# Probabilities scaled per head in the first attention layer, and the V Wo product ahead of the query projection in the second

## What was changed

In the first layer the reciprocal of the four row sums becomes two, one for each head of the unit. The first stands right behind the low part of the query on VectorE. GpSimd scales the probabilities head by head, and `rs_ready`, `pn_ready` and `pc_ready` count two for each unit. In the second layer the V Wo product stands ahead of the query projection on TensorE, and its split into high and low ahead of the query's on ScalarE and VectorE. No arithmetic changes.

```diff
 attn_pool
-                    pool.wait_ge(L.rs_ready, u + 1)
-                    r = rs[:, par, :]
-                    p4 = probs[:, par, :, :]
...
-                    scaled(p4[:, :, 0:256], p4[:, :, 0:256], 256).then_inc(L.pn_ready, 1)
-                    pool.tensor_tensor(pctx[:, par, :, :, :].rearrange("p q h k -> p h q k"),
...
+                    for h in range(2):
+                        pool.wait_ge(L.rs_ready, u * 2 + (h + 1))
+                        p2 = probs[:, par, 2 * h:2 * h + 2, :]
+                        r2 = rs[:, par, 2 * h:2 * h + 2].unsqueeze(2)
+                        pool.tensor_tensor(p2[:, :, 0:256], p2[:, :, 0:256], r2.to_broadcast([P, 2, 256]), ALU.mult)\
+                            .then_inc(L.pn_ready, 1)
+                        pool.tensor_tensor(pctx[:, par, :, h, :], p2[:, :, 256:320], r2.to_broadcast([P, 2, CTX]), ALU.mult)\
+                            .then_inc(L.pc_ready, 1)
 attn_pe
-                pe.wait_ge(L.pn_ready if js[0] == 0 else L.pc_ready, v + 1)
+                pe.wait_ge(L.pn_ready if js[0] == 0 else L.pc_ready, v * 2 + 2)
 attn_dve
+                def inverse_sum(h):
+                    if not exists(u, UNITS):
+                        return
+                    dve.wait_ge(L.exp_done, u * 4 + (2 * h + 2))
+                    wait(dve, L.pc_ready, u * 2 - 2)
+                    dve.reciprocal(rs[:, par, 2 * h:2 * h + 2], sm[:, par, 2 * h:2 * h + 2]).then_inc(L.rs_ready, 1)
...
                         .then_inc(L.q_lo, 1)
+                inverse_sum(0)
                 if even and exists(n - 1, NB):
...
-                if exists(u, UNITS):
-                    dve.wait_ge(L.exp_done, (u + 1) * 4)
-                    wait(dve, L.pc_ready, u - 1)
-                    dve.reciprocal(rs[:, par, :], sm[:, par, :]).then_inc(L.rs_ready, 1)
+                inverse_sum(1)
 attn1_pe (the same block, moved from behind the transposes of pn1)
+                if exists(w, UNITS):
...
+                    three(pe, o_bank[0][:, :], [x[:, h % 2, bp * P:(bp + 1) * P] for x in vT],
+                          [x[:, h, :] for x in wo_s], True, True).then_inc(L.vw_mm, 1)
+
                 if exists(k, UNITS):
                     gk, head = (g, s % 4) if s < 4 else (g + 1, s - 4)
 attn1_act (moved from the end of the slot)
+                if exists(w, UNITS):
...
+                        ins = act.copy(hi, o_bank[0][rows, :])
+                    ins.then_inc(L.vw_hi, 1)
                 if exists(k, UNITS):
                     head, half = s % 4, (s // 4 + 1) % 2
 attn1_dve (moved from behind the low part of pT1)
+                if exists(w, UNITS):
...
+                        ins = dve.tensor_tensor(lo, o_bank[0][rows, :], hi.bitcast(F32), ALU.subtract)
+                    ins.then_inc(L.vw_lo, 1)
                 if exists(k, UNITS):
                     head, half = s % 4, (s // 4 + 1) % 2
```

More of the change, by code:

```diff
@@ L422, in slot @@
                 if exists(u, UNITS):
-                    pool.wait_ge(L.rs_ready, u + 1)
-                    r = rs[:, par, :]
-                    p4 = probs[:, par, :, :]
-                    def scaled(dst, src, n):
-                        return pool.tensor_tensor(dst, src, r.unsqueeze(2).to_broadcast([P, 4, n]), ALU.mult)
-                    scaled(p4[:, :, 0:256], p4[:, :, 0:256], 256).then_inc(L.pn_ready, 1)
-                    pool.tensor_tensor(pctx[:, par, :, :, :].rearrange("p q h k -> p h q k"),
-                                       p4[:, :, 256:320].rearrange("p (h q) k -> p h q k", h=2),
-                                       r.rearrange("p (h q) -> p h q", h=2).unsqueeze(3).to_broadcast([P, 2, 2, CTX]),
-                                       ALU.mult).then_inc(L.pc_ready, 1)
+                    for h in range(2):
[6 more added lines that the diff above has]
+                            .then_inc(L.pc_ready, 1)
                 query_norm_pool(pool, L, g, s)
@@ L921, in slot @@
                     mm.then_inc(L.vt_mm, 1)
+                if exists(w, UNITS):
+                    gw = g + 1 if s == 7 else g
+                    bp, h = (s + 1) % 8 // 4, (s + 1) % 4
+                    pe.wait_ge(L.vt_lo, gw + 1)
+                    pe.wait_ge(L.o_conv, gw * HPG + (h + 1))
+                    wait(pe, L.vw_lo, w)
+                    three(pe, o_bank[0][:, :], [x[:, h % 2, bp * P:(bp + 1) * P] for x in vT],
+                          [x[:, h, :] for x in wo_s], True, True).then_inc(L.vw_mm, 1)
                 if exists(k, UNITS):
@@ L945, in slot @@
                     mm.then_inc(L.t_mm, 1)
[L947 to L954, removed]
                 if exists(t, UNITS):
@@ L1016, in slot @@
                     ins.then_inc(L.vt_hi, 1)
+                if exists(w, UNITS):
+                    bp = (s + 1) % 8 // 4
+                    gw = g + 1 if s == 7 else g
+                    act.wait_ge(L.vw_mm, w + 1)
+                    wait(act, L.d_mm, gw * 8 + (4 * bp - 4))
+                    for rows, (hi, _) in vw_parts(vw, s):
+                        ins = act.copy(hi, o_bank[0][rows, :])
+                    ins.then_inc(L.vw_hi, 1)
                 if exists(k, UNITS):
@@ L1038, in slot @@
                     act.copy(wo_s[0][:, h, :], raw_o[:, h % 2, :]).then_inc(L.wo_hi, 1)
[L1039 to L1046, removed]
             run_slots(act, slot)
@@ L1093, in slot @@
                     ins.then_inc(L.vt_lo, 1)
+                if exists(w, UNITS):
+                    dve.wait_ge(L.vw_hi, w + 1)
+                    for rows, (hi, lo) in vw_parts(vw, s):
+                        ins = dve.tensor_tensor(lo, o_bank[0][rows, :], hi.bitcast(F32), ALU.subtract)
+                    ins.then_inc(L.vw_lo, 1)
                 if exists(k, UNITS):
@@ L1111, in slot @@
                     dve.tensor_tensor(lo, t_bank[1 - par][:, 0:256], hi.bitcast(F32), ALU.subtract).then_inc(L.t_lo, 1)
[L1112 to L1116, removed]
                 if exists(t, UNITS):
```

## What the kernel has to compute

```python
q = rms_norm((latents @ Wq).reshape(...), q_norm_w)      # 32 heads
k = rms_norm((kv @ Wk).reshape(...), k_norm_w)           # 8 groups
v = (kv @ Wv).reshape(...)
scores = q @ k^T / sqrt(128)
probs = softmax(scores)
out = (probs @ v).reshape(bsz, q_len, 32 * 128)
return out @ Wo
...
x = x + tanh(g_xattn[0]) * xattn0(layernorm(x), ctx)
x = x + tanh(g_ffn[0]) * mixture_of_expert_biases(layernorm(x))
x = x + tanh(g_xattn[1]) * xattn1(layernorm(x), ctx, mask)
x = x + tanh(g_ffn[1]) * mxfp4_linear(layernorm(x))
```

## The kernel as it stood

| what | us |
|---|---|
| time, median of 3 runs (1521.27 to 1525.52) | 1524.61 |
| the profiled execution, its own time | 1526.21 |
| its span, first to last instruction | 1524.2 |
| TensorE busy in the span | 1376.0 (90%) |
| VectorE / ScalarE / GpSimd busy | 991.1 / 853.3 / 842.9 |
| first layer, 80 to 860 us of the span: TensorE busy in 780.00 | 753.48 |
| second layer, 1000 to 1480 us: TensorE busy in 480.00 | 448.30 |

### Profiler output for the unedited kernel

How to read it: one execution, slowest core, us unless ns; L and a number is a source line. 1 busy time by engine, 2 the same in 40 slices (tenths; PEclk the granted TensorE clock), 3 DMA queues, 4 the chain that set the end, 5 groups by cost and what they waited for, 6 DMA issues and landing times.

```text
span 1524.2 us, 25661 instructions
## 1 busy us (share of the span) xinstructions
PE 1376.0 (90%) x7558; PEld 1151.4 (76%) x7560; DVE 991.1 (65%) x2325; ACT 853.3 (56%) x2233; POOL 842.9 (55%) x914
## 2 busy tenths in 40 slices
PE   5789999999999999999999865799999999999736
PEld 4678888888888888888888652478888888888622
DVE  5256555565655655666555659657777777787776
ACT  3365565565565656555556522267677777777500
POOL 5375475575564654754753427266666666665233
PEclk9899999999999999999999996899999999999855
DMA  3010010010100100100100002011211211210001
GB/s 119 8 49 22 1 57 15 4 51 14 34 28 7 45 24 0 48 21 0 69 14 2 0 15 76 8 56 36 70 34 34 69 34 37 66 35 20 1 0 55
DMA packets 27379, 48.66 MB, mean 32 GB/s; under 512 B 3841, under 2 KB 3969, under 8 KB 27330
## 3 DMA queue, kind: packets, MB, share of 16 engines
q1 hardware_dynamic: 27330, 48.06, 9.9%
HBM read 45.95 MB, written 2.10 MB: 32 GB/s over the span
## 4 chain that ended last, share of the span: by engine, by line
PE 63%; DVE 11%; ACT 8%; POOL 7%; issue 6%; DMA 1%; DVEq 0%; ACTq 0%; SPq 0%; POOLq 0%
PE q_bank L277 8%; PE q_bank L279 8%; PE q_bank L278 7%; PE d_bank L277 5%; PE d_bank L279 5%; PE d_bank L278 5%; PE s_bank L892 3%; POOL probs L428 3%; PE o_bank L277 3%; PE o_bank L279 3%; PE o_bank L278 3%; PE t_bank L487 2%; ACT sq L309 2%; ACT probs L619 2%; PE t_bank L318 2%
## 5 line engine op out<-in xcount | busy, mean ns | idle before, releaser
L428 POOL TENSOR_TENSOR probs<-probs,rs 128x1024 f32<-128x1024 f32 x64 | 121.3, 1895 | 278.5 <-DVE rs L759 278.5
L619 ACT ACTIVATE probs<-s_bank,nb,rq 128x320 f32<-128x320 f32 x256 | 156.8, 620 | 150.6 <-DVE nb L710 150.6
L277 PE MATMUL q_bank<-xT_lo,wq_hi 128*128 128x512 f32 x480 | 199.6, 416 | 5.9 <-DVE vc_lo L784 4.5
L279 PE MATMUL q_bank<-xT_hi,wq_hi 128*128 128x512 f32 x480 | 190.9, 398 | 0.0
L278 PE MATMUL q_bank<-xT_hi,wq_lo 128*128 128x512 f32 x480 | 190.1, 396 | 0.0
L293 POOL TENSOR_TENSOR rq<-rq_var,mhalf 128x8 f32<-128x8 f32 x64 | 106.5, 1663 | 115.3 <-DVE rq_var L326 115.3
L736 DVE TENSOR_TENSOR qT_lo<-q_bank,qT_hi 128x512 fp32r<-128x512 f32 x60 | 41.5, 692 | 173.2 <-ACT sq L309 173.2
L309 ACT ACTIVATE sq<-q_bank 64x512 f32<-64x512 f32 x240 | 142.5, 594 | 7.5 <-PE t_bank L318 4.6
L301 POOL TENSOR_TENSOR sq<-sq 128x512 f32<-128x512 f32 x64 | 82.7, 1292 | 81.0 <-ACT sq L309 80.2
L1115 DVE TENSOR_TENSOR vw_lo<-o_bank,vw_hi 64x512 fp32r<-64x512 f32 x128 | 88.2, 689 | 48.8 <-ACT vw_hi L1045 47.9
L706 DVE TENSOR_REDUCE nmx<-s_bank 128x1 f32<-128x320 f32 x256 | 113.0, 482 | 2.0
(11 more groups left out here) (284 smaller groups left out, 4198.1 us busy)
## 6 DMA issues: line engine op xcount, KB each, us to landing
raw_a<-in_wq SPq DMA_DIRECT2D x64, 256.0 KB, 2.6
raw_a<-in_wkv SPq DMA_DIRECT2D x32, 256.0 KB, 2.7
raw_o<-in_wo SPq DMA_DIRECT2D x32, 256.0 KB, 2.7
raw_o<-in_wo SPq DMA_DIRECT2D x8, 512.0 KB, 4.0
raw_a<-in_wo SPq DMA_DIRECT2D x8, 512.0 KB, 3.5
xs<-in_x SPq DMA_DIRECT2D x8, 256.0 KB, 5.4
out<-xs SPq DMA_DIRECT2D x8, 256.0 KB, 2.0
rows_in<-in_fw SPq DMA_DIRECT2D x1, 1024.0 KB, 5.8
```

The costliest lines, as they stand in the source:

```text
L277: pe.matmul(dst, lhs[0], rhs[1], start=start, stop=False)
L279: return pe.matmul(dst, lhs[0], rhs[0], start=False, stop=stop)
L428: return pool.tensor_tensor(dst, src, r.unsqueeze(2).to_broadcast([P, 4, n]), ALU.mult)
L619: act.activation(probs[:, par, j, 0:320], s_bank[j % 2][:, 0:320], ACT.Exp, bias=nb[:, par, j:j + 1], scale=rq[:, head, tile:tile + 1], ac ...
```

## A guess before measuring

The prediction took TensorE to set the time in both attention stages, its waits being what could be won. From 1524.6 us it took 14 us (first layer) and 5 us (second): about 1505 us, between 1495 and 1519 us.

## Measured

New time over old: 0.9773, so faster.

| what | before | after |
|---|---|---|
| time, median | 1522.94 (4 runs, 1519.38 to 1525.52) | 1488.45 (4 runs, 1487.62 to 1489.11) |
| ratio after / before | | 0.9773, 95% interval 0.9752 to 0.9795 |
| span of the profiled execution | 1524.2 | 1486.7 |
| first to last accumulation, first layer | 798.9 | 776.5 |
| first to last accumulation, second layer | 435.0 | 418.8 |

What follows compares the result with a forecast made beforehand.

Steps and rivals of the forecast that it cites:

- 14 us from the first layer: First layer, TensorE's wait for the scaled probabilities: 14 us of its 19.0 us in 22 waits would be saved.
- 5 us from the second: Second layer, TensorE's waits for V Wo's low part (4.4 us) and scaled probabilities (4.3 us): 5 of 8.7 us saved.
- estimated 1.05 us for 512 columns: First layer, GpSimd scaling after the last exponential: 1.05 us for the remaining 512 columns, 0.85 us less than before.
- The 5 us held back: First layer: the part of the 19.0 us wait beyond 14 us, not counted because TensorE would meet some next wait sooner.
- TensorE sets the time in both stages, and what can be won there is its listed waits.: Both attention stages: TensorE's instructions stand nearly back to back, so only its waiting time, 19.0 and 8.7 us, can be won.
- Slower through a queue behind the V Wo evacuation: Second layer, ScalarE and VectorE: query evacuation and exponentials delayed 0.4 us in 64 slots, 26 us, about 1536 us; slower 0.07.

## Looking back

### Why the prediction was right in its direction and wrong in its size

The forecast was 1505 us, 14 us from the first layer and 5 us from the second. Measured were 1488.45 us against 1522.94 us, below the 1495 us at which the range began. Both terms were too small.

**Main cause of the gain.** The larger part comes from the first layer, where one head is scaled before the other head's exponentials are done, so that 1.04 us and not 1.90 us of GpSimd work stand between the last reciprocal and TensorE's transposes; with this part alone the kernel took 1501.66 us, 21.9 us less. The smaller part comes from the second layer, where the V Wo product and its split into high and low run ahead of the query's; with this part alone the kernel took 1513.14 us, 10.4 us less. Together that is 32.3 of the 34.5 us. In the profiled executions, from the first to the last accumulation into the residual, the first layer became 22.4 us shorter and the second 16.2 us, 2.6 us of these through a higher granted clock at its end.

**First layer: "14 us of the 19.0, since TensorE will meet some next wait sooner".** The mechanism was right and the estimated 1.05 us for 512 columns measured 1.04. The 5 us held back were a mistake: nothing came back. Between the first and the last accumulation TensorE's wait for the scaled probabilities fell from 17.4 to 1.7 us and its wait for the low part of Wo from 2.2 to 0.3 us. TensorE's whole idle time there fell by 17.5 us. The other 4.9 us of the 22.4 stand in no list of waits: the same matmuls (4386 and 4383 in the trace) were shown busy for 767.65 us before and 762.71 us after. That the early start does it, and not the smaller pieces, was shown for the last group, where no query projection is left: with both reciprocals late in VectorE's stream a slot took 10.64 us, against 10.16 before and 9.29 after. In the groups ahead of it that kernel took 104.4 us a group (105.6 before, 103.3 after), but the first head still led by 0.80 us there, so the two are not separated.

**"TensorE sets the time in both stages, and what can be won there is its listed waits."** This is the step that failed, in the first layer by the 4.9 us above and in the second layer altogether. The waits that I counted in the second layer came to 8.7 us, of which I took 5; the layer gained 16.2 us, while those same waits hardly changed (8.7 to 7.8 us). About 7.1 of the 8.7 us stood in the last group, and only 1.7 us in the seven groups ahead of it, which gained 9.05 us. There are two reasons.

First, the layer's last group (its last eight accumulations, behind the last query projection) is another regime: VectorE, not TensorE, sets its full slots. I read one slot of the middle and the sum of TensorE's waits. In the last group VectorE stood still 1.06 us for the exponentials and then 0.39 us for the high part; the slot fell from 7.05 to 5.5 us. Three runs show it. With a second PSUM bank and nothing else, which takes away TensorE's wait of up to 1.05 us, the slot stayed at 7.05 us. With that bank and the split moved ahead, so that the low part runs in the gap, and TensorE's order still the old one, it fell to 5.49 us. With TensorE and ScalarE in the new order but the low part late, it took 6.56 us. The granted clock did not set these slots: they took 7.04 to 7.05 us at clocks from 0.52 to 0.76, and 5.48 to 5.54 us at clocks from 0.69 to 1.00. This regime gave 4.6 us. Of the 7.2 us by which the last group became shorter, 2.6 us lie behind its full slots, nearly all in the last two, which ran at a granted clock of 0.50 before and 1.00 after; the same second layer, run with the first layer of before, ended at 0.50 as well, so I don't count them to the order.

Second, a busy TensorE is not one that runs at its pace. In 60 us of the steady part, the groups ahead of the last, before (length, busy time of PE, of its weight loads, of DVE, ACT and POOL with instructions, granted clock, DMA share, GB/s):

```profile
1090.00:1150.00 60.00, 59.76 (x334) 50.40 (x332) 46.45 (x119) 42.54 (x106) 40.42 (x42) 1.00 0.14 44
```

and after:

```profile
1070.00:1130.00 60.00, 60.00 (x344) 51.63 (x343) 46.82 (x124) 43.03 (x108) 41.66 (x43) 1.00 0.16 48
```

TensorE's busy share rose from 99.6% to 100%, which would allow 0.24 us in 60; the group became 2.2% shorter (56.87 to 55.64 us), 9.05 us over seven groups. Over one whole group (1028.40 to 1085.27 us before, 1007.10 to 1062.74 us after) the same 319 or 320 matmuls were shown busy for 56.63 us before and 55.64 us after, both at a granted clock of 1.00, so 0.99 of the 1.23 us came off what is shown as work. A matmul of 512 columns is shown 0.39 us long and followed by the next after 0.23 us, so by these two numbers a wait of up to 0.16 us leaves no gap in the row. The weight loads of the group took 48.02 and 47.95 us, nearly the same; in 60 us they took 50.40 us before and 51.63 us after, 2.4% more, and so followed the real pace. The Trainium skill, Perfetto Trace Analysis, section Identifying the Most-Contended Engine, says that matmul busy time is a poor measure of how close TensorE is to its roofline, since its instructions are pipelined, and that the busy share of the weight loads is one to use instead; these two rows agree.

**Slower through a queue behind the V Wo evacuation.** The forecast's way to a slower end was that the query's evacuation, now behind the product's, comes later. No such cost shows: the group became 1.23 us shorter, and in the steady groups ScalarE's wait for TensorE's query projection grew from 48.7 to 74.6 us, and VectorE's wait ahead of the query's low part from 9.5 to 57.4 us, so both are there early and TensorE's projection comes last.

**What stays open.** In the steady groups the 1.23 us a group were not put down to one engine's order, and which waits hid in the busy time is not shown. With the split alone moved ahead the group took 60.5 us, with TensorE and ScalarE in the new order and the low part left late 78.7 us: with one bank the places on TensorE and VectorE must move together. A second bank is free in the last group only, so the two couldn't be parted in the steady groups. The two parts alone add up to 32.3 of the 34.5 us; whether the rest is the higher clock at the end of the changed kernel, 2.6 us in the one execution that was profiled, is not shown either.

### What to carry to other kernels

Where a transfer of work between engines ends in one large operation, cut it where its inputs come in parts and let the early part run in idle time; its worth is the time taken off the last part (0.86 us a slot here), and only slots that wait for it pay. Before summing the waits of the engine that looks full, look at each regime of the stage, the last group above all, and at the gaps in the in-order stream of its helpers: work that stands behind two waits in a row (1.06 and 0.39 us) can fill the first of them. With one buffer, move the producer and the one who empties it together, since moving one side alone made the kernel 34.6 us and 163.5 us slower than before in two of the runs.

### What the runs showed that I had not expected

- Removing a listed wait of TensorE can be worth nothing: a second bank took away up to 1.05 us in each of three slots, and they stayed at 7.04 to 7.05 us. The Trainium skill, Perfetto Trace Analysis, section Matmuls, advises to rotate independent matmul groups through different PSUM banks. No gain came of it here (1523.86 against 1523.58 us), because VectorE, which empties the bank, set the slot.
- One late block of 1.38 us a slot made the steady groups 23 us longer each (55.64 to 78.7 us), twice its own length times eight: TensorE's front then waits for VectorE's end, 51 times and 99.1 us in 504 us of these groups.
- The same second layer ended with a granted clock of 0.50 in one profiled execution and 1.00 in another, and each of its last two slots took 3.83 or 2.56 us.
